# Attention maxima in quarters with a lag of 18 steps, and the last batch divided and projected on chip

**Trace summary.** The page is one execution under the profiler, slowest core; times in us unless marked ns, Lnnn a source line. Parts: engine busy times, 40 slices in busy tenths (PEclk is TensorE's granted clock), DMA queues, the critical chain, the costliest instruction groups (busy, mean ns, idle before and its releaser), DMA issues. The chain is left out here.

```text
span 1765.5 us, 31679 instructions
## 1 busy us (share of the span) xinstructions
PE 1423.5 (81%) x11904; PEld 623.8 (35%) x11904; DVE 1301.2 (74%) x1964; ACT 1116.2 (63%) x1538; POOL 409.9 (23%) x513
## 2 busy tenths in 40 slices
PE   2569999998597947479999996447999999869894
PEld 1212222223566944112222222311222222357794
DVE  6789999993553237899999992789999999255323
ACT  6428888887342424348888885634888888734341
POOL 3421111110144544400111110251011111014454
PEclk9959999999598977769999998586999999959897
DMA  7521222211023741411222211051122221102375
GB/s 221 196 80 52 67 79 74 71 54 34 7 68 109 220 125 56 177 64 59 75 71 67 76 48 35 10 209 65 58 75 72 67 67 53 36 5 71 116 218 165
DMA packets 101818, 153.17 MB, mean 87 GB/s; under 512 B 22923, under 2 KB 70939, under 8 KB 100818
## 3 DMA queue, kind: packets, MB, share of 16 engines
q1 hardware_dynamic: 96690, 142.89, 26.1%
q0 software_dynamic: 4992, 8.45, 1.4%
HBM read 99.78 MB, written 52.15 MB: 86 GB/s over the span
## 5 line engine op out<-in xcount | busy, mean ns | idle before, releaser
L946 DVE TENSOR_REDUCE maxes<-f_att_ring 128x2 f32<-128x1024 f32 x512 | 603.1, 1219 | 29.3 <-PE f_att_ring L853 20.3
L992 ACT ACTIVATE f_att_probs<-f_att_ring 128x1024 f32<-128x1024 f32 x512 | 518.6, 1036 | 80.1 <-PE f_att_ring L877 72.0
L898 PE MATMUL f_att_ps_o<-f_att_probs,v 128*9 128x256 f32 x4096 | 320.4, 386 | 4.2 <-ACT f_att_probs L992 4.0
L946 DVE TENSOR_REDUCE maxes<-a_att_ring 128x2 f32<-128x1024 f32 x256 | 301.2, 1220 | 13.3 <-PE a_att_ring L853 8.6
L992 ACT ACTIVATE a_att_probs<-a_att_ring 128x1024 f32<-128x1024 f32 x256 | 259.2, 1036 | 38.6 <-PE a_att_ring L877 34.4
L853 PE MATMUL f_att_ring<-k_stack,q_stack 48*128 48x512 bf16 x1024 | 211.1, 411 | 68.3 <-PEq L1490 28.5
L877 PE MATMUL f_att_ring<-q_stack,k_stack 51*128 51x512 bf16 x1024 | 202.9, 393 | 7.2 <-DMA q_stack<-f_att_m_part 6.7
L898 PE MATMUL a_att_ps_o<-a_att_probs,v 128*9 128x256 f32 x2048 | 159.0, 383 | 2.1 <-ACT a_att_probs L992 2.0
L1305 ACT ACTIVATE f_moe_hidden<-f_moe_psh,f_moe_weights 128x256 f32<-128x256 f32 x184 | 76.8, 470 | 126.6 <-PE f_moe_psh L1252 125.7
L853 PE MATMUL a_att_ring<-k_stack,q_stack 48*128 48x512 bf16 x512 | 104.9, 408 | 39.3 <-PEq L450 19.3
L877 PEld LDWEIGHTS f_att_ring<-q_stack,k_stack 51*128 51x128 bf16 x1024 | 49.2, 93 | 223.1 <-DVE maxes L946 133.8
(11 more groups left out here) (181 smaller groups left out, 1677.4 us busy)
## 6 DMA issues: line engine op xcount, KB each, us to landing
f_moe_weights<-in_mlp SPq DMA_DIRECT2D x46, 578.0 KB
q_stack<-q_dram SPq DMA_DIRECT2D x96, 96.0 KB
k_stack<-k_dram SPq DMA_DIRECT2D x96, 96.0 KB
v<-v_dram SPq DMA_DIRECT2D x24, 288.0 KB, 4.2
q_dram<-f_proj_part SPq DMA_DIRECT2D x16, 384.0 KB, 2.8
k_dram<-f_proj_part SPq DMA_DIRECT2D x16, 384.0 KB, 2.6
q_stack<-q_dram SPq DMA_DIRECT2D x96, 64.0 KB
k_stack<-k_dram SPq DMA_DIRECT2D x96, 64.0 KB
```

The costliest lines, as they stand in the source:

```text
L898: last = pe.matmul(ps_o[32 * g:32 * g + VW, j % 2, q], v_sb[b % 2][:, kt, 4 * j + g, :], probs[:, (8 * j + 2 * kt + g // 2) % PROBS, g % 2 ...
L946: dve.tensor_reduce(by_pair[:, half, :, c], ring_slot("queries", r * UNITS + w), AX.X, ALU.max).then_inc(q_maxed, 1)
L992: act.activation(probs[:, v % PROBS], ring_slot("keys", b * UNITS + v), ACT.Exp, scale=SCALE).then_inc(exp_done, 1)
```

**Timings so far.**

| | before |
|---|---|
| median of 3 runs | 1765.11 us (1763.04 to 1767.78) |
| profiled execution, its own time | 1767.56 us |
| its span in the trace | 1765.5 us |
| mean granted clock of PE | 0.895 |
| busy, share of the span | PE 81%, DVE 74%, ACT 63%, POOL 23% |
| first maxima to last addition of the second attention | 743.9 to 1106.3 us |

**Task.**

```python
x = x + 0.5 * ffn(layernorm(x), ...)      # holds an attention (bias) and a mixture of experts
x = x + attn(layernorm(x), ...)           # attention with rotary positions, no bias
x = x + 0.5 * ffn(layernorm(x), ...)

# each attention:
scores = jnp.einsum('bqhd,bkhd->bhqk', q, k) / jnp.sqrt(jnp.float32(dh))
attn = jax.nn.softmax(scores, axis=-1)
ctx = jnp.einsum('bhqk,bkhd->bqhd', attn, v).reshape(b, s, d)
x = x + ctx @ Wo + bo
```

**Modification.** Five things change. The maxima go their way in quarters of a batch (8 steps) instead of halves, so there are twice as many passes of half the size. LAG is 18 instead of 24. The DMAs that write the maxima's rows are issued by POOL, and SP's list is reordered. The last batch no longer goes through DRAM: for each group of four heads PE spreads the denominators over the partitions with a product with a matrix of marks (`den_marks`) into an output bank, DVE inverts and divides in place, and PE projects the four groups in one accumulation with a w_o laid out by group (`w_o_by_group`, zero in the unused rows). Three of these four groups are done at steps of the last batch's keys' units; the projection banks are now three, and the last batch is projected sixth. The setup zeroes `w_o_by_group` and issues nine more loads.

```diff
+        self.den_marks = sb("den_marks", [P, P])
+        self.w_o_by_group = sb("w_o_by_group", [P, 2, HEADS // 4, D])
...
-WEIGHT_LOADS = 16
+WEIGHT_LOADS = 25
...
-        (k.part_marks[:], a["part_marks"]),
+        (k.part_marks[:], a["part_marks"]), (k.den_marks[:], a["den_marks"]),
+        *((k.w_o_by_group[32 * g:32 * g + DH, i], w.rearrange("(j g d) o -> g d j o", j=HEADS // 4, d=DH)[g])
+          for i, w in enumerate((a["w_o"], a["a_w"][5])) for g in range(4)),
     ]
+    sp.wait_ge(k.groups_zeroed, 1)
     for dst, src in loads:
...
+                pool.memset(k.w_o_by_group[:], 0.0).then_inc(k.groups_zeroed, 1)
+                pool.wait_ge(k.groups_zeroed, 1)
...
+    QUARTERS = 4
+    QU = UNITS // QUARTERS
+    HM = MAXES // QUARTERS
     MR = PARTS * HM
     HQ = SEQ // 2
-    LAG = 24
+    LAG = 18
     PV_LAG = 3
     BLOCKS = 2 * KT * GROUPS
     O_STEP = BLOCKS // GROUPS
     PROBS = 8
 
+    DEN_STEPS = [(BATCH - 1) * UNITS + LAG + v for v in (16, 22, 30)]
...
+        def out_bank(b):
+
+            return (ring[:, 2, 0], ring[:, 2, 1], ps_o[:, 0])[b % 3]
...
-        def load_max(sp, b, half):
-
-            sp.wait_ge(m_split, 2 * b + half + 1)
-            for m in range(2):
-                at = m * ROW_TILE + MAX_ROW
-                sp.dma_start(k.q_stack[b % 2][at:at + PARTS, half * PAIRS // 2:(half + 1) * PAIRS // 2, :],
-                             m_part[m * MR // 2:(m + 1) * MR // 2, half, :]).then_inc(m_loaded[half], 16)
 
...
             for r in range(BATCH + 1):
-                if r >= 1:
-                    load_max(sp, r - 1, 1)
-                if r >= 2:
-                    regroup(sp, r - 1)
                 if 1 <= r < BATCH:
                     sp.wait_ge(v_loaded, 16 * r)
                     if r >= 2:
                         sp.wait_ge(pv_done, BLOCKS // 2 * (r - 1))
                     load_v(k, sp, r, r % 2, v_loaded)
                 if r < BATCH - 1:
+                    sp.wait_ge(loaded[0], 16 * STACK_LOADS * (r + 1))
                     if r >= 1:
                         sp.wait_ge(k_scored, UNITS * (r - 1) + UNITS // 2)
-                    else:
-                        sp.wait_ge(loaded[0], 16 * STACK_LOADS)
                     load_stack(sp, r + 1, 0)
-                if r < BATCH:
-                    load_max(sp, r, 0)
                 if r >= 2:
                     spread(sp, r - 1)
+                if 1 <= r < BATCH:
+                    store_outputs(sp, r)
                 if r < BATCH - 1:
+                    sp.wait_ge(loaded[1], 16 * STACK_LOADS * (r + 1))
                     if r >= 1:
                         sp.wait_ge(k_scored, UNITS * r)
-                    else:
-                        sp.wait_ge(loaded[1], 16 * STACK_LOADS)
                     load_stack(sp, r + 1, 1)
                 if 1 <= r < BATCH:
-                    store_outputs(sp, r)
-
-            store_outputs(sp, BATCH)
-            sp.wait_ge(o_stored, 16 * 4 * BATCH)
-            sp.wait_ge(o_free, BATCH)
-            for j in range(GROUPS):
-                heads = slice(32 * j, 32 * j + 32)
-                sp.dma_start(o_den[heads, :], o_rows[j, :, DH:, :].to_broadcast([4, DH, SEQ])
-                             ).then_inc(d_spread, 16)
-                sp.dma_start(o_num[heads, :], o_rows[j, :, 0:DH, :]).then_inc(n_loaded, 16)
+                    regroup(sp, r)
...
-            def turn_maxes(b, half):
-
-                pe.wait_ge(m_repeated, 2 * b + half + 1)
-                moved = GROUPS * (b - 1) + 2 if half == 0 else GROUPS * b
-                if moved > 0:
-                    pe.wait_ge(o_moved, moved)
-                pe.transpose(ps_o[0:MR, 1, 0:P], m_thrice[:], k.ident[:]).then_inc(m_turned, 1)
+            def turn_maxes(idx):
+
+                pe.wait_ge(m_repeated, idx + 1)
+                if idx > 2:
+                    pe.wait_ge(o_moved, idx - 2)
+                pe.transpose(ps_o[0:MR, (idx + 1) % 2, 0:P], m_thrice[:], k.ident[:]).then_inc(m_turned, 1)
 
             def score_keys(b, v):
 
                 j, kt, two = v // 8, v % 8 // 2, v % 2
                 pair = 2 * j + two
-                if v == 0:
-                    pe.wait_ge(m_loaded[0], 16 * 2 * (b + 1))
-                if v == UNITS // 2:
-                    pe.wait_ge(m_loaded[1], 16 * 2 * (b + 1))
+                if v % QU == 0:
+                    pe.wait_ge(m_loaded[v // QU], 16 * 2 * (b + 1))
                 await_ring("keys", b * UNITS + v)
                 out = ring_slot("keys", b * UNITS + v)
                 for m in range(2):
@@ -890,10 +880,9 @@
                         pe.wait_ge(v_loaded, 16 * b + 16)
                     if GROUPS * b + j >= 2:
                         pe.wait_ge(o_moved, GROUPS * b + j - 1)
-                    if j == 1:
-                        pe.wait_ge(m_moved, 2 * b + 2)
-                    if j == 3 and b < BATCH - 1:
-                        pe.wait_ge(m_moved, 2 * b + 3)
+                    if b == BATCH - 1 and j >= 2:
+                        pe.wait_ge(g_inverted, j - 1)
+                    pe.wait_ge(m_moved, min(GROUPS * b + j + 2, QUARTERS * BATCH))
                 for g in range(4):
                     last = pe.matmul(
                         ps_o[32 * g:32 * g + VW, j % 2, q], v_sb[b % 2][:, kt, 4 * j + g, :],
@@ -902,6 +891,12 @@
                         tile_position=(0, 32 * g))
                 if i == 1:
                     last.then_inc(pv_done, 1)
+
+            def spread_den(j, out):
+
+                pe.wait_ge(o_moved, GROUPS * (BATCH - 1) + j + 1)
+                pe.wait_ge(m_moved, QUARTERS * BATCH)
+                pe.matmul(out, k.den_marks[:], o_sb[:, j, :], start=True, stop=True).then_inc(g_spread, 1)
 
             for r in range(BATCH + 1):
                 for w, two in units_of(r):
@@ -913,55 +908,81 @@
                         n = two[0] * BLOCKS + two[1] - PV_LAG
                         if 0 <= n < BATCH * BLOCKS:
                             apply_v(*divmod(n, BLOCKS))
-                    if r >= 1 and w == 1:
-                        turn_maxes(r - 1, 1)
-                    if r < BATCH and w == UNITS // 2 + 1:
-                        turn_maxes(r, 0)
+                    if r * UNITS + w in DEN_STEPS:
+                        j = DEN_STEPS.index(r * UNITS + w)
+                        spread_den(j, ps_o[:, j % 2])
+                    turned = (r * UNITS + w) // QU - 1
+                    if w % QU == 1 and 0 <= turned < QUARTERS * BATCH:
+                        turn_maxes(turned)
 
             pe.wait_ge(q_maxed, UNITS * BATCH)
             pe.wait_ge(exp_done, UNITS * BATCH)
-            for b in range(BATCH):
-                if b < BATCH - 1:
-                    pe.wait_ge(o_free, b + 2)
-                else:
-                    pe.wait_ge(last_divided, 1)
-                if b >= 6:
-                    pe.wait_ge(out_added, b - 5)
+            pe.wait_ge(g_inverted, GROUPS - 1)
+            def project_outputs(b):
+
+                pe.wait_ge(o_free, b + 2)
+                if b >= 3:
+                    pe.wait_ge(out_added, b - 2)
                 for t in range(TPB):
                     at = b * SEQ + t * P
-                    last = pe.matmul(ring[:, b % 6 // 2, b % 2, t * P:(t + 1) * P], k.x_feat[:, at:at + P],
+                    last = pe.matmul(out_bank(b)[:, t * P:(t + 1) * P], k.x_feat[:, at:at + P],
                                      w_out, start=True, stop=True)
                 last.then_inc(out_multiplied, 1)
+
+            for b in range(BATCH - 3):
+                if b == 2:
+                    spread_den(GROUPS - 1, ps_o[:, 1])
+                project_outputs(b)
+            for j in range(GROUPS):
+                pe.wait_ge(g_divided, j + 1)
+                for t in range(TPB):
+                    last = pe.matmul(ring[:, t // 2, t % 2, 0:P], o_sb[:, j, t * P:(t + 1) * P],
+                                     w_groups[:, j, :], start=(j == 0), stop=(j == GROUPS - 1))
+            last.then_inc(out_multiplied, 1)
+            for b in range(BATCH - 3, BATCH - 1):
+                project_outputs(b)
 
         @block.vector
         def _(dve):
             for i in range(2):
                 dve.memset(ps_o[:, i], 0.0).then_inc(o_zeroed, 1)
-            by_pair = maxes[:].rearrange("p (f m c) -> p f m c", f=2, m=2)
+            by_pair = maxes[:].rearrange("p (f m c) -> p f m c", f=QUARTERS, m=2)
+            def divide_group(j, spread_out):
+
+                dve.wait_ge(g_spread, j + 1)
+                dve.reciprocal(inverse[:, j % 2], spread_out).then_inc(g_inverted, 1)
+                dve.wait_ge(g_inverted, j + 1)
+                dve.tensor_tensor(o_sb[:, j, :], o_sb[:, j, :], inverse[:, j % 2],
+                                  ALU.mult).then_inc(g_divided, 1)
+
             for r in range(BATCH + 1):
                 for w in range(UNITS):
                     if r < BATCH:
```

(97 more changed lines are left out.)

**Predicted.** DVE's maxima were taken to bound the kernel while queries' and keys' units run side by side, its ends otherwise. 5.7 + 8.5 - 2.5 - 2 is 9.7 us per attention, 29 in all: 1736 us, range 1722 to 1753.

**Effect.** The kernel now needs 1.4% less time.

The changed kernel took 1741.09 us (median of 4 runs, 1740.31 to 1741.42) against 1764.57 us of the kernel before on the same chip (median of 4): a ratio of 0.986, 95% interval 0.9848 to 0.9873, or 23.5 us faster. The profiled execution has a span of 1738.8 us (before: 1765.5) and a mean granted clock of PE of 0.911 (before: 0.895).

What follows compares the result with a forecast made beforehand.

Steps and rivals of the forecast that it cites:

- The last batch: Each attention's end: division and projection on chip take 12 to 13 us instead of 21.0, saving about 8.5 us.
- The lag: Last steps with keys' units only, at ACT's pace of 0.94 us each: six fewer save 5.7 us per attention.
- The costs in the tail: PE's tail: three spreads, about 0.9 us each, and a product of values behind a 3.35 us reciprocal: 2 to 3 us.
- The steady steps: Steps with maxima: sixteen more turnings at 0.31 us on PE and as many moves on ACT cost about 2 us.
- The nine extra loads: Nine more loads fall under the normalization and cost nothing.
- The way to a slower kernel: Each quarter's turning and moving stalls DVE 1.5 us, near 1875 us; milder 0.7 us, about 1798; slower at 0.04.

Runs made afterwards that it cites:

- the maxima's part: Kernel before with quarters, LAG 18, rows sent by POOL and SP's list reordered, last batch still through DRAM: 1755.70 us, ratio 0.9924.

**Why the prediction was right, and where it was not.**

The forecast was 1736 us, in a range of 1722 to 1753, and faster at 92 in 100; the measured time is 1741.09 us, 23.5 us faster than before where 29 were forecast. The main cause is the one that had the largest term: the last batch of each attention is divided and projected on chip and no longer goes through DRAM. With this part alone the kernel took 1746.2 us against 1767.7, and the stretch from the first projection to the last addition fell from 21.1 to 11.7 us in each of three attentions. Of these 21.5 us, 17.2 are in the stretches that this part changes; the rest lies where it changes nothing.

**The last batch, forecast 8.5 us per attention.** Right, and a little more: 9.5 us. The estimate of 12 to 13 us for the new stretch was measured as 11.6. The one inversion left in it (3.36 us) runs beside the projections of other batches; PE is busy for 10.9 of 11.7 us. About 1 us of the gain was in no term: before, the last projection ran at the low clock behind its long wait and took 2.08 us, and eight such matmuls now take about 1.05.

**The lag, forecast 5.7 us per attention.** The forecast was that six steps fewer in the tail, which runs at ACT's pace, save 5.7 us. Right by itself: with quarters, lag 18 and the sending by POOL, but the last batch still through DRAM, the tail (last maxima to first projection) fell from 24.6 to 18.5 us, 6.1 us. The statement that no new wait for the rows would come held too; the old one of 3.3 to 3.6 us at each attention's first keys' unit, which the prediction had not spoken of, even went. But in the changed kernel next to nothing of this gain is left, 0.3 us, because of the next term.

**The costs in the tail, forecast 2 to 3 us per attention.** This is the term that was mis-sized: it measured 5.8 us, the difference between 24.3 us with the whole change and 18.5 without the last batch's part. The prediction had PE's three products that spread the denominators (1.1 us each on PE where 0.9 was forecast, but only 1.4 us longer in all, as PE stood idle for 1.5 us of that tail without them) and one product of values waiting for an inversion (1.6 us). It left out that the third inversion holds up the first projection (1.2 us), and that PE's clock falls to 1.2 GHz for 3.4 us behind the first wait; 1.6 us are left for that. With the three inversions replaced by copies of the same size, which take 0.69 us instead of 3.36, the tail was 19.9 us and the kernel took 1727.3 us. So lag and costs together, forecast as a gain of 3.2 us, gave 0.3.

**The steady steps, forecast as 2 us lost per attention.** The sum was nearly right, 0.6 us lost, and both of its parts were off. The quarters with lag 18 cost 5.1 us, not 2: eight steps take 9.94 us instead of 9.76. The prediction's own figures pointed there: sixteen more turnings at 0.31 us are 5.0 us, and it gave no reason for the 2 us that it put down. The smaller lag has a share in it that the prediction did not see: in the changed kernel with its lag back at 24 an undisturbed eight steps took 9.86 us, so about 0.10 us of the 0.18 go with the quarters and 0.08 with the lag. A gain that the prediction did not see stood against it: SP, freed of the wait for the maxima, issues its other transfers in time. With nothing changed but who sends the maxima's rows, and SP's list with it, the stretch fell from 317.9 to 313.5 us and the kernel took 1758.3 us against 1767.7. In the trace about half of that gain, 6.6 of 13.3 us, lies in two half-batches of the third attention of before, where ACT waited 1.8 and 1.9 us for stored outputs and PE's granted clock then fell to 1.2 GHz for 3.4 us. ACT's waits of this kind were 8.4 us before in the whole run and none after; what comes from other late transfers is not separated.

**The nine extra loads, forecast to cost nothing.** Nearly so: the first maxima start 91.1 to 92.2 us into the span in the five kernels that have them and 90.7 to 91.1 in the three without.

**The sum.** Forecast 9.7 us per attention, measured 9.1. That it came so near is in part luck, because the misses nearly cancel: 3.3 us more lost in the tail (5.8 for 2.5), and against it 1.0 us more from the projection, 0.4 more from the lag and 1.4 less lost in the steady steps. The difference of the medians, 23.5 us, is less than the 27.4 of the three attentions in one trace each; the profiled execution of before was 3 us above its median, and it holds the two falls of the clock just named.

The parts do not add up: alone, the last batch's part gave 21.5 us and the maxima's part 12.0, of which 9.4 are the sending by POOL (1758.3 us alone); together they gave 23.5. About 6 of the missing 10 us are the tail, where the last batch's part costs 3.7 us with LAG 24 and 5.8 with LAG 18, three times over. The rest lies in the stretch with maxima, which was 2.2 us per attention shorter with the last batch's part alone though that changes nothing there. And with quarters and the smaller lag left out of the change the kernel took 1743.0 us, 24.5 less than the kernel before beside it, as much as with them within what can be told.

**The way to a slower kernel.** The prediction feared that every quarter's turning and moving could stall DVE by 1.5 us, or 0.7. That did not come: a quarter takes 0.18 us longer, with the smaller lag counted in.

**What to carry to other kernels.**

A serial end through DRAM, here a store, a spreading load, an inversion and one projection, is the first place to look even in a kernel whose PE and DVE are 96 to 97% busy in the middle: with that end alone put on chip the kernel was 21.5 us faster, with everything 23.5, while a finer pipeline bought 6.1 us per attention at one end and paid 5.1 in the middle. Work that is moved into a tail needs a buffer that nobody else needs next; an inversion that reads an accumulation bank holds the next accumulation there until it is done, here 1.59 us of wait behind an inversion of 3.36. And a step that is placed at a fixed point of an in-order engine belongs to the lag it was placed for: with the changed kernel's lag alone put back to 24, DVE waited 104 us in all at one such inversion, and the kernel took 1870.9 us instead of 1741.1.

A wait in the list of an engine that issues DMAs also holds back what stands behind it: with the waits for the maxima's rows, and their sending, moved from SP to POOL the kernel was 9.4 us faster.

**What the runs showed of the hardware that was not expected.**

PE's granted clock fell to 1.2 GHz for 3.4 us in the tail of all three attentions of the changed kernel, behind a wait of 1.6 us, in a stretch where PE was otherwise busy. With the last batch's part alone the same wait was 1.5 us, and the clock fell in none of the three. In the kernel without quarters and lag 18 it was 1.5 us too, and the clock fell in the first attention alone, whose tail took 30.7 us against 29.1 and 28.7. In the changed kernel with its lag back at 24 the wait was 1.6 us again, and the clock fell in the third attention alone, whose tail took 29.8 us against 28.3 in the other two. In the kernel before it fell behind waits of 1.93 and 2.09 us in the third attention, and not behind one of 1.84 us in the second. So a gap of 1.5 to 2 us may cost the clock or not, and where a tail with a fall stands beside one without it, the fall cost 1.4 to 2 us.

POOL issues a pair of DMAs for a half-batch of the maxima's rows in 1.26 us and SP in 1.5 us, and PE's wait for them hardly changes (3.33 against 3.64 us in the second attention). POOL's busy time grew from 409.9 to 602.2 us over the run; DVE's maxima took 1220 ns before and 1219 after, so POOL's extra work did not slow them.
